# A spectral mixing kernel: the second DFT stage gets a stationary table, and the second layer is transposed

### What is the reference?

```python
Z = rfft2(x, axes=(-2, -1), norm='ortho')        # x: (4, 512, 128, 128)
Zr, Zi = ...                                     # 8 blocks of 64 channels
hr = gelu(Zr @ w1r - Zi @ w1i + b1r);  hi = gelu(Zr @ w1i + Zi @ w1r + b1i)
yr = softshrink(hr @ w2r - hi @ w2i + b2r, 0.01); yi = softshrink(hr @ w2i + hi @ w2r + b2i, 0.01)
# only the first 64 x 33 modes are taken from yr, yi; the rest stay Zr, Zi
y = irfft2(modes, s=(128, 128), norm='ortho')
return x + einsum('oc,bchw->bohw', fuse_w, y)
```

### Which lines change?

The forward half now goes in eight units of 64 channels. `s1` results are kept as an fp32r hi part (ScalarE) and a lo part (VectorE). `s2` has the height table as weights, split the same way, and the data as moving operand: three fp32r products for the real and three for the imaginary part, on 16 channels as soon as these are through `s1`, one pair of `s1` jobs behind. Its output has modes on partitions, so the transposes come before `l1` and not behind `l2`. `l2` has the hidden values as weights and gives its output transposed; VectorE adds the bias, ScalarE rectifies both signs out of SBUF, VectorE subtracts twice. Weights and biases are loaded at the start, and GpSimd splits the mixing weights.

```diff
+    jobs = pair(0, 0) + pair(1, 0) + s2(0, 0) + pair(2, 0) + s2(1, 0) + pair(3, 0) + s2(2, 0)
+    for u in range(LAST):
+        jobs += pair(0, u + 1) + s2(3, u) + ([("l2", 2, u - 1)] if u else [])
+        jobs += i1(0) + [("t", 0, u), ("t", 1, u)] + pair(1, u + 1) + s2(0, u + 1)
+        jobs += i1(1) + [("t", 2, u), ("l1", 0, u)] + i1(2) + [("l1", 1, u)]
+        jobs += pair(2, u + 1) + s2(1, u + 1) + i1(3) + ([] if back is None else [("i0", 0, back)])
+        jobs += [("l2", 0, u), ("l1", 2, u)] + pair(3, u + 1) + s2(2, u + 1) + [("l2", 1, u)]
+    u = LAST
+    jobs += s2(3, u) + [("l2", 2, u - 1), ("i2", 0, FIRST), ("t", 0, u), ("t", 1, u), ("i2", 1, FIRST), ("t", 2, u), ("l1", 0, u)]
+    jobs += [("i2", 2, FIRST), ("l1", 1, u), ("l2", 0, u), ("l1", 2, u), ("l2", 1, u), ("i1", 0, FIRST), ("l2", 2, u)]
...
                 elif stage == "s2":
-                        for i in range(8 if cb == 0 else min(8, KW - 8 * j)):
-                            last = mm(o, re, f_hr, start=True, stop=real_only)
-                            if not real_only:
-                                last = mm(o, im, f_hi, start=False, stop=True)
+                    for half in range(2):
+                        o = bank(n, half)[:, 0:2 * 4 * KW]
+                        for r in range(2):
+                            y_hi, y_lo = [y[:, (2 * j + half) % YB, :, r, :] for y in (Y_hi, Y_lo)]
+                            mm(o, f_hi[:, r, :], y_hi, start=(r == 0), stop=False)
+                            mm(o, f_hi[:, r, :], y_lo, start=False, stop=False)
+                            last = mm(o, f_lo[:, r, :], y_hi, start=False, stop=(r == 1))
+                elif stage == "l2":
+                    for i in range(KC):
+                        for ri in range(2):
+                            last = mm(slot(n, ri * KH, (ri + 1) * KH)[:, i * BS:(i + 1) * BS], hid[:, j % 2, i * KH:(i + 1) * KH],
+                                      mlp_w[:, u // 2, 2 + u % 2, ri * BS:(ri + 1) * BS], start=True, stop=True)
...
# ScalarE
-                    copy(bw_out(cb, S1_C * j), s1_out(n, 0), ACT.Copy).then_inc(evac["b_act"], 1)
+                    copy(y_of(Y_hi, j), both(n, 4 * R2), ACT.Copy).then_inc(evac["y_hi"], 1)
...
+                    copy(above[:, step % 2, :], q[:, step % 2, :], ACT.Relu, bias=minus_lam[:, :]).then_inc(above_ready, 1)
+                    copy(q[:, step % 2, :], q[:, step % 2, :], ACT.Relu, scale=-1.0, bias=minus_lam[:, :]).then_inc(shrunk_ready, 1)
...
# VectorE
-                    copy(bw_out(cb, S1_C * j + 4), s1_out(n, 1)).then_inc(evac["b_dve"], 1)
+                    nc.vector.tensor_tensor(y_of(Y_lo, j), both(n, 4 * R2), y_of(Y_hi, j).bitcast(fp32),
+                                            ALU.subtract).then_inc(evac["y_lo"], 1)
...
+                    nc.vector.tensor_tensor(shrink_view(q[:, step % 2, :]), shrink_view(slot(n)[:, 0:2 * LN]), b,
+                                            ALU.add).then_inc(evac["q_dve"], 1)
...
+                    nc.vector.tensor_tensor(v, shrink_view(above[:, step % 2, :]), Zt[:, unit % 2, kws, :], ALU.subtract).then_inc(pos_ready, 1)
+                    nc.vector.tensor_tensor(v, v, shrink_view(q[:, step % 2, :]), ALU.subtract).then_inc(v_ready, 1)
```

More of the change, by code:

```diff
@@ L28 @@
 NCONST = R2 + 5 * P
+UNITS = NB
 FIRST = CB - 1
+LAST = UNITS - 1
 XC = 16
 XB = 4
-X_CHUNKS = P // XC
+CHUNKS = BS // XC
 S1_C = 8
[L36 to L40, removed]
+S1_JOBS = BS // S1_C
+YB = 4
+KC = 11
+LN = KC * KH // 2
+L_JOBS = KW // KC
+T_PAIRS = (6, 6, 5)
+T_FIRST = (0, 12, 24)
 KN = KW - 1
@@ L44 @@
 EB = 4
[L48 to L55, removed]
 ETB = 3
@@ L92, in forward_jobs @@
 def forward_jobs():
[L98 to L134, removed]
@@ L135, in forward_jobs, with pair, s2, i1 @@
-    return jobs
+    def pair(k, u):
+        return [("s1", 2 * k, u), ("s1", 2 * k + 1, u)] if u < UNITS else []
+    def s2(k, u):
+        return [("s2", k, u)] if u < UNITS else []
+    jobs = pair(0, 0) + pair(1, 0) + s2(0, 0) + pair(2, 0) + s2(1, 0) + pair(3, 0) + s2(2, 0)
+    for u in range(LAST):
+        back = u // 2 - 1 if u % 2 == 0 and u else None
+        def i1(j):
+            return [] if back is None else [("i1", j, back)]
+        jobs += pair(0, u + 1) + s2(3, u) + ([("l2", 2, u - 1)] if u else [])
[3 more added lines that the diff above has]
+        jobs += [("l2", 0, u), ("l1", 2, u)] + pair(3, u + 1) + s2(2, u + 1) + [("l2", 1, u)]
@@ L138, in slots @@
+    return jobs + [("i2", n, FIRST) for n in range(FIRST + 3, len(AHEAD))]
 def slots():
@@ L161, with with_later, spectral_mix @@
 DONE = {job: n + 1 for n, job in enumerate(JOBS)}
[L165 to L170, removed]
+COUNT = {job: sum(other[0] == job[0] for other in JOBS[:n + 1]) for n, job in enumerate(JOBS)}
+def with_later(stage, name, gap):
+    steps = list(JOBS)
+    for job in JOBS:
+        if job[0] == stage:
+            n = gap(job)
+            at = JOBS.index(job) + n + 1
+            place = steps.index(JOBS[at]) if at < len(JOBS) else len(steps)
+            steps.insert(place, (name, job[1], job[2]))
+    return steps
+DVE_STEPS = with_later("l2", "v", lambda job: 0 if job[2] == LAST else 3)
+ACT_STEPS = with_later("i2", "u", lambda job: 0 if job[1] >= FIRST else 2)
+def spectral_mix(nc, xw, xp, mlp, b1, b2, fuse_t, const, out, spill):
     fp32 = mybir.dt.float32
@@ L188, in spectral_mix @@
         cst = sb("cst", [P, NCONST])
-        f_w = cst[:, 0:SN]
-        f_hr, f_hi, g_h, g_w, ident = [cst[:, R2 + P * n:R2 + P * (n + 1)] for n in range(5)]
+        f_w = cst[:, 0:SN].rearrange("p (r m) -> p r m", r=2)
+        f_h = cst[:, R2:R2 + 2 * P]
+        g_h, g_w, ident = [cst[:, R2 + P * n:R2 + P * (n + 1)] for n in range(2, 5)]
+        f_hi = sb("f_hi", [P, 2, P], fp32r)
+        f_lo = sb("f_lo", [P, 2, P], fp32r)
         g_parts = sb("g_parts", [P, 2, W], fp32r)
@@ L202, in spectral_mix @@
         xt = xbuf[:, :, :].rearrange("p n (k q) -> p n k q", k=CB)
[L204 to L211, removed]
         E_hi = sb("E_hi", [P, EB, 2 * I1_KW, P], fp32r)
         E_lo = sb("E_lo", [P, EB, 2 * I1_KW, P], fp32r)
-        e0 = sb("e0", [P, CB, HO])
-        with nc.sbuf_tensor("Bw", [P, 2, R2, P], fp32) as Bw:
-            pass
+        hid = sb("hid", [P, 2, 2 * LN])
+        q = sb("q", [P, 2, 2 * LN])
+        above = sb("above", [P, 2, 2 * LN])
+        minus_lam = sb("minus_lam", [P, 1])
         et, u_hi, u_lo = [], [], []
@@ L223, in spectral_mix @@
         u_hi.append(sb("u_hi0", [P, CB, TP], fp32r))
-        u_lo.append(sb("u_lo0", [P, CB, TP], fp32r))
-        sb("Bw_rest0", [P, P * R2 - 2 * (TH * C + CB * TP)])
+        with nc.sbuf_tensor("Y_hi", [P, YB, 2, 2, 4 * KW], fp32r) as Y_hi, nc.sbuf_tensor("Y_lo", [P, YB, 2, 2, 4 * KW], fp32r) as Y_lo:
+            pass
         et.append(sb("et2", [P, TH, C], fp32r))
         u_hi.append(sb("u_hi1", [P, CB, TP], fp32r))
+        sb("Y_rest", [P, YB * 2 * R2 * 8 - TH * C - CB * TP])
+        with nc.sbuf_tensor("Zt", [P, 2, KW, BS], fp32) as Zt:
+            pass
@@ L228, in spectral_mix @@
+        u_lo.append(sb("u_lo0", [P, CB, TP], fp32r))
+        sb("Zt_rest0", [P, KW * BS - CB * TP])
+        ot_odd = sb("ot_odd", [P, CB, TP])
+        sb("Zt_rest1", [P, KW * BS - CB * TP])
+        with nc.sbuf_tensor("modes", [P, KW, KH], fp32) as modes:
+            pass
+        u_odd = sb("u_odd", [P, CB, TP])
+        sb("modes_rest", [P, KW * KH - CB * TP])
+        with nc.sbuf_tensor("V", [P, KW, P], fp32) as V:
+            pass
         u_lo.append(sb("u_lo1", [P, CB, TP], fp32r))
@@ L239, in bw_out @@
[L239 to L246, removed]
+        sb("V_rest", [P, KW * P - 2 * CB * TP])
+        u = [fuse_raw[:, :, :], u_odd[:, :, :]]
+        ot = [ot_even[:, :, :], ot_odd[:, :, :]]
+        ps = ctx.enter_context(nc.psum_tensor("ps", [P, 8, 512], fp32))
         def bank(n, half):
@@ L249, in bank, with slot, both @@
             return ps[:, 2 * SLOT[n] + half, :]
[L251 to L255, removed]
+        def slot(n, p0=0, p1=P):
+            return ps[p0:p1, 2 * SLOT[n]:2 * SLOT[n] + 2, :].rearrange("p a n -> p (a n)")
+        def both(n, width):
+            return ps[:, 2 * SLOT[n]:2 * SLOT[n] + 2, 0:width]
@@ L409, in _, with evacuated @@
             mm = nc.tensor.matmul
-            def taken(stage, j, cb):
-                n = j + 1
-                counts = {"s1": {"b_act": n, "b_dve": n}, "s2": {"z_act": n, "z_dve": n}, "l1": {"h_act": n}, "l2": {"y_act": n},
-                          "t": {"v_act": min(n, T_JOBS - 1), "v_dve": n}, "i0": {"e0_act": n}, "i1": {"e_dve": n}, "i2": {"u_ready": n}, "mix": {}, "mix_next": {}}[stage]
-                if stage == "s2":
-                    return {"z_act": s2_count(cb, j), "z_dve": s2_count(cb, j)}
-                return {name: cb * PER[name] + v for name, v in counts.items()}
+            def evacuated(job):
+                for name in EVACUATED[job[0]]:
```

(142 more changed lines are left out.)

320 lines of the change are left out of this document (89 added, 231 removed).

### What does the profiler show before the change?

How to read it: one execution, slowest core, us unless ns; L and a number is a source line. 1 busy time by engine, 2 the same in 40 slices (tenths; PEclk the granted TensorE clock), 3 DMA queues, 4 the chain that set the end, 5 groups by cost and what they waited for, 6 DMA issues and landing times.

```text
span 476.2 us, 9827 instructions; the slowest of 8 cores (471.4 to 476.2 us)
## 1 busy us (share of the span) xinstructions
PE 446.9 (94%) x3998; PEld 364.9 (77%) x3998; DVE 293.6 (62%) x594; ACT 190.5 (40%) x368; POOL 93.1 (20%) x93
## 2 busy tenths in 40 slices
PE   2599999899999999999898899999999999999996
PEld 2597887688776887768765688888888888888885
DVE  0124536733569355686568687787777777777762
ACT  1127557435686456864596222212211211211210
POOL 2000000000001000000210244344334334334330
PEclk9989999999999999999999999999999999999999
DMA  7994646996457936786122689977777777764113
GB/s 196 298 321 168 246 151 209 298 339 268 158 198 240 339 154 181 264 274 258 48 65 110 206 223 258 314 257 250 257 242 246 261 269 227 237 217 204 80 54 132
DMA packets 49563, 103.76 MB, mean 218 GB/s; under 512 B 3056, under 2 KB 35824, under 8 KB 41584
## 3 DMA queue, kind: packets, MB, share of 16 engines
q1 hardware_dynamic: 49072, 102.08, 65.0%
q0 software_dynamic: 448, 1.06, 0.9%
HBM read 69.58 MB, written 33.55 MB: 217 GB/s over the span
## 4 chain that ended last, share of the span: by engine, by line
PE 80%; DVE 7%; DMA 5%; ACT 5%; issue 1%; SPq 1%; DVEq 0%
PE ps L448 12%; PE ps L446 12%; PE ps L447 12%; PE ps L504 10%; PE ps L471 9%; PE ps L440 6%; PE ps L488 6%; PE ps L491 6%; PE ps L540 5%; DMA xbuf<-xw 4%; ACT shrunk L615 3%; DVE E_lo L703 2%; PE ps L512 1%; DVE modes L695 1%; ACT E_hi L633 1%; DVE modes L693 1%
## 5 line engine op out<-in xcount | busy, mean ns | idle before, releaser
L446 PE MATMUL ps<-u_hi,fuse_hi 128*128 128x512 f32 x256 | 101.5, 396 | 0.5 <-DVE ot_even L749 0.5
L448 PE MATMUL ps<-u_hi,fuse_lo 128*128 128x512 f32 x256 | 101.2, 395 | 0.0
L447 PE MATMUL ps<-u_lo,fuse_hi 128*128 128x512 f32 x256 | 101.1, 395 | 0.0
L471 PE MATMUL ps<-cst,xbuf 128*64 128x66 f32 x2048 | 72.5, 232 | 16.8 <-DMA xbuf<-xw 13.4
L471 PEld LDWEIGHTS ps<-cst,xbuf 128*64 128x64 f32 x2048 | 67.6, 145 | 25.7 <-issue 19.7
L794 POOL TENSOR_TENSOR u_lo<-modes,u_hi 128x512 fp32r<-128x512 f32 x32 | 41.4, 1293 | 87.4 <-ACT u_hi L571 73.1
L794 POOL TENSOR_TENSOR u_lo<-fuse_raw,u_hi 128x512 fp32r<-128x512 f32 x32 | 41.5, 1297 | 82.8 <-ACT u_hi L571 70.5
L448 PEld LDWEIGHTS ps<-u_hi,fuse_lo 128*128 128x128 f32 x256 | 48.4, 189 | 10.7
L446 PEld LDWEIGHTS ps<-u_hi,fuse_hi 128*128 128x128 f32 x256 | 48.3, 189 | 9.2 <-DVE ot_even L749 0.7
L447 PEld LDWEIGHTS ps<-u_lo,fuse_hi 128*128 128x128 f32 x256 | 48.4, 189 | 8.7 <-issue 0.2
L571 ACT ACTIVATE u_hi<-modes 128x512 fp32r<-128x512 f32 x32 | 20.3, 633 | 80.8 <-DVE modes L676 80.8
(11 more groups left out here) (56 smaller groups left out, 518.3 us busy)
## 6 DMA issues: line engine op xcount, KB each, us to landing
xbuf<-xw SPq DMA_DIRECT2D x31, 1024.0 KB, 7.1
et<-spill SPq DMA_DIRECT2D x64, 256.0 KB, 5.5
xbuf<-xp SPq DMA_DIRECT2D x16, 1024.0 KB, 9.5
out<-ot_even SPq DMA_DIRECT2D x8, 1024.0 KB, 7.4
spill<-E_hi SPq DMA_DIRECT2D x14, 512.0 KB, 6.2
spill<-E_lo SPq DMA_DIRECT2D x14, 512.0 KB, 7.4
out<-modes SPq DMA_DIRECT2D x7, 1024.0 KB, 7.4
xbuf<-xw SPq DMA_DIRECT2D x2, 512.0 KB, 7.9
```

The lines of the kernel that those rows point to most:

```text
L446: mm(mix_out(o), w_hi, u_hi[m % 2][:, k, :], start=(k == 0), stop=False)
L447: mm(mix_out(o), w_hi, u_lo[m % 2][:, k, :], start=False, stop=False)
L448: return mm(mix_out(o), w_lo, u_hi[m % 2][:, k, :], start=False, stop=(k == CB - 1))
L471: last = mm(bank(n, i // 4)[h0:h0 + H // 2, (i % 4) * SN:(i % 4 + 1) * SN], xc[:, q % XB, c0 + i, h0:h0 + H // 2], f_w, start=True, stop=True)
```

### How fast was the old version?

| what | us |
|---|---|
| median of three runs | 475.77 (475.56 to 476.29) |
| span of the profiled execution, slowest core | 476.2 |
| TensorE busy | 446.9 |
| VectorE busy | 293.6 |
| ScalarE busy | 190.5 |
| TensorE idle in 0 to 100 us | 17.1 |
| TensorE idle in 100 to 230 us | 2.4 |
| TensorE idle in 230 to 476 us | 9.7 |
| L488 / L491 (`s2`), records | 262 / 256 |
| share of the chain that ended last: PE, DVE, DMA, ACT | 80%, 7%, 5%, 5% |

### What did the forecast say?

TensorE was taken to bound the kernel: 475.8 us, less 10 of TensorE work and 3 of fill, plus 3 for the last unit and 3 for loaded engines and slots, gives about 468.5 us, range 461 to 478.

### What happened to the run time?

Slower: a run takes 5.5% more time than it did.

The changed kernel is slower: a median of 506.32 us over five runs (499.3 to 511.87) beside 476.29 us before (475.56 to 476.67). The ratio is 1.055 (95% interval 1.048 to 1.063); it is that of the two least disturbed runs of the five, 499.3 and 506.01 us (in the second, two cores were still granted a clock of only 0.93 and 0.92), which is why it is smaller than the medians' own 1.063.

A forecast was written before the change was run, and what follows sets the result against it.

The forecast's parts named there:

- I give 3 us for that: ScalarE and VectorE at about 20 and 19 us per 26 us unit, freeing four first-stage slots in turn: 3 us lost.
- strongest way to a slower kernel: ScalarE, nearly 80% loaded, frees first-stage banks late; TensorE waits about 2 us in eight units: about 484 us; slower 0.17.
- The TensorE term of 10 us less: TensorE work: second DFT stage 12 us less, second layer 2 us more, other stages keeping their counts; net 10 us less.
- The last unit: End of forward half: no DFT stage to hide behind, five-step shrinkage chain of some 4.4 us; 3 us lost.
- The fill: TensorE idle in the first 100 us: s2 starts after 16 channels, no longer after 64, returning about 3 us.

### Why was the prediction wrong?

It forecast 468.5 us (461 to 478), that is faster by 7 us, and gave a slower kernel a chance of 0.17. The kernel is 5.5% slower (ratio 1.055, interval 1.048 to 1.063; profiled span 497.4 for 476.2 us).

**The main cause is a wait inside an engine's list, not work.** ScalarE's two rectifications read what VectorE's bias addition writes, and they stand in ScalarE's list ahead of the PSUM readings of the following jobs. While VectorE is late, ScalarE stands still with finished TensorE results behind it, VectorE in turn waits for ScalarE's hi part before it can read the lo part, and TensorE runs out of its four PSUM slots. With the rectifications replaced by two of the same size at the same places that wait for nobody (the shrinkage left out), the kernel took 474.75 us; without them 474.52 us; as it was, 499.3 us in its profiled run (ratios to the kernel before 0.996, 0.995 and 1.055). With the rectifications one job later in ScalarE's list and nothing else touched it took 486.49 us (ratio 1.020), and with the whole shrinkage on VectorE, the same results and 12 us more VectorE work, 480.04 us (1.007). VectorE is late in part because it reads a low part of each first-stage result after ScalarE has read the high part: with that result not split, and the rectifications where they were, the kernel took 488.98 us, though TensorE had more to do. With both edits it took 486.19 us; TensorE's idle time was 50.4 us with neither edit, 36.9 and 31.3 us with one, and 29.1 us with both, so the two gains are largely one and the same. The Trainium skill says in "TensorE: Matmul & The Clock Gate", section "Architectural detail: the array is 16× 32×32, not 1× 128×128", that ScalarE and VectorE are strict FIFO queues; the trace agrees, for ScalarE idled 2.98 us in front of a rectification, the last 0.9 us of them with a complete inverse result in PSUM as the next reading behind it, and read it 2.6 us after it was complete.

**The step that failed worst: "I give 3 us for that", for the loaded engines and the four slots.** It was weighed as load (20 us of ScalarE in a unit of 64 channels), and as a load it costs 0.2 us, less than the noise (474.75 for 474.52). As a chain of waits it cost about 21 us of TensorE idle (50.4 for 29.3 us). The prediction named late first-stage banks as its strongest way to a slower kernel, at 2 us a unit and 484 us; it had the engine right, ScalarE with its list in order, and both the mechanism and the size wrong, as it put the delay down to ScalarE's load. The readings that came late are those of the inverse job (8.1 us of TensorE waits in three places), of the transposes (4.6 us) and of the second stage (2.6 us).

**The TensorE term of 10 us less was mis-sized.** It was 2.5 us for each block of 128 channels. With rectifications that wait for nobody, the two middle blocks took 57.5 and 60.6 us from one block's first inverse job to the next one's, and before 59.0 and 59.0 us: on average nothing was saved. The timeline of TensorE in the changed kernel says why, beside that of before:

```profile
70.28 0.39 PE L444 MATMUL ps<-Y_hi,f_hi 128*128 128x264 f32 x1
70.51 0.28 PE L445 MATMUL ps<-Y_lo,f_hi 128*128 128x264 f32 x1
...
71.73 0.28 PE L446 MATMUL ps<-Y_hi,f_lo 128*128 128x264 f32 x1
71.94 1.50 PE L470 MATMUL ps<-mlp_w,hid 128*64 128x64 f32 x44
73.38 1.45 PE L463 MATMUL ps<-modes,mlp_w 128*128 128x352 f32 x4
74.76 2.09 PE L433 MATMUL ps<-cst,xbuf 128*64 128x66 f32 x64
```

```profile
127.30 1.45 PE L504 MATMUL ps<-modes,mlp_w 128*128 128x352 f32 x4
128.59 1.35 PE L504 MATMUL ps<-hid,mlp_w 128*128 128x352 f32 x4
```

The step from one new second-stage matmul to the next is 0.12 us, as forecast. But a job of twelve takes 1.66 us from 70.28 to 71.94 and not 1.42: its first and last steps are 0.23 and 0.21 us. The second layer takes 1.44 us a job (71.94 to 73.38), where before it took 1.27 (128.59 to 129.86, when the next first-stage job starts), and the first layer, held to be unchanged, takes 1.38 us behind it for 1.29 before. Added up over the two middle blocks, from the start of each record to the start of the next and without idle time, in us:

| two middle blocks | before | after |
|---|---|---|
| second stage | 29.6 | 26.0 |
| second layer | 15.0 | 16.9 |
| first layer | 15.2 | 16.1 |
| all of TensorE's work | 115.6 | 115.5 |
| TensorE idle | 2.4 | 14.5 |

For four blocks that makes the second stage 7 us cheaper and not 12 (59 to 52 us, where 57 to 45 was forecast), the second layer 4 us dearer and not 2, and the first layer 2 us dearer and not unchanged, so next to nothing is gained where 10 us were forecast.

**The last unit** was given 3 us of loss. From the first inverse job of block 2 to the pair of `i2` jobs behind the last inverse job the changed kernel takes 70.9 us and took 62.6 before, 8.3 us more; up to the first tile that waits for the inverse results to come back from HBM it is 9.9. With rectifications that wait for nobody the first stretch takes 63.3 us, so this too is mostly the round trip between the engines: TensorE waits 5.1 us there for the end of the shrinkage, and 0.9 us when VectorE does it alone. How much of that is the order of ScalarE's list, and how much the length of the five steps themselves, no run tells apart, as the one with the later rectifications left the last unit as it was. The clock falls in it too. The rows are windows of the changed kernel, with the granted clock as the number before the DMA share; the second is the stretch ahead of the first:

```profile
253.00:265.00 12.00, 8.96 (x58) 6.14 (x59) 9.12 (x19) 4.22 (x9) 2.54 (x2) 0.58 0.01 1
240.00:253.00 13.00, 11.52 (x202) 10.57 (x201) 8.60 (x15) 9.70 (x15) 0.00 (x0) 1.00 0.77 232
```

The granted clock was 0.58 over these 12 us, so most of them were at the lower of its two levels, 1.2 GHz, in a stretch in which TensorE was idle a quarter of the time with waits of up to 1.9 us; a second-layer job took 2.62 us there for 1.50 elsewhere. Even if all of its 9.0 us of work had run at the lower level, the full one would have given back no more than 4.5 us. The kernel with free rectifications has such a stretch as well (0.84 over 230 to 262 us), so it doesn't tell the two apart. "TensorE: Matmul & The Clock Gate" of the Trainium skill, section "HAM oscillation — how this bites in real kernels", describes such a fall between bursts of matmuls; the trace agrees in kind.

**The fill was right**, 3 us less for the start: TensorE's wait for input fell from 13.4 to 9.6 us in all, and with rectifications that wait for nobody TensorE idles 12.7 us of the first 90, for 16.0 before, and the first inverse job starts at 80.8 us instead of 85.2. In the changed kernel the waits had eaten this by then (84.8).

**What stays open.** With the rectifications one job later the kernel is still 12 us above the one without them (486.49 for 474.52 us). Of the 14.0 us between the two profiled spans 7.8 are idle time (36.9 for 29.1 us) and 6.2 are TensorE's busy time, at a granted clock of 0.986 for 0.993; that the idle part is the same round trip is argued from the 480.04 us of the shrinkage on VectorE alone, as a kernel with the rectifications several jobs later was not run. What the lower clock costs was not isolated in any run. With the first stage's result not split as well, idle time is down to 29.1 us, and what is left over the kernel without rectifications (484.1 for 471.2 us of span) is TensorE's busy time, 455.0 for 442.1 us, of which the fp32 second stage is some 10.

### What carries over to other kernels?

A step that one in-order engine can't start before another has answered must not stand in its list ahead of PSUM readings: price it by the latest moment at which the other engine answers, not by its own duration, and put it behind the readings that TensorE's slots depend on. A round trip between two evacuating engines (here a bias addition, two rectifications, two subtractions) can cost far more than doing all of it on the more loaded one (here 499.3 us for 479.1, profiled). And when TensorE stages are cut into jobs of little over a microsecond, price a job from its first start to the next job's first start, since the steps at its edges (0.2 us each here) are as large as two of those inside.

### What was not expected of the hardware?

While GpSimd splits the mixing weights, VectorE is slower. In the changed kernel's timeline the two subtractions that run beside it took 1.30 and 1.83 us, and 0.88 and 0.89 us some 9 us earlier. The first two of these rows lie before GpSimd's work (92.05 to 101.2 us), the last two in it, and the fence behind them has one row of that work.

```profile
85.09 0.88 DVE L636 TENSOR_TENSOR V<-above,Zt 128x704 f32<-128x704 f32 x1
86.00 0.89 DVE L638 TENSOR_TENSOR V<-V,q 128x704 f32<-128x704 f32 x1
94.14 1.30 DVE L636 TENSOR_TENSOR V<-above,Zt 128x704 f32<-128x704 f32 x1
95.48 1.83 DVE L638 TENSOR_TENSOR V<-V,q 128x704 f32<-128x704 f32 x1
```

```profile
94.78 1.78 POOL L715 TENSOR_TENSOR fuse_lo<-fuse_raw,fuse_hi 128x512 fp32r<-128x512 f32 x1
```

GpSimd's own subtraction takes 1.78 us there for 1.28 beside it. The Trainium skill's "GPSIMD Engine Reference" states in section "1. Specifications" that GpSimd shares SBUF interfaces with VectorE and contends with VectorE instructions that are in a two-port performance mode or have two SBUF inputs; these subtractions have two, and the trace agrees. In the kernel with the shrinkage on VectorE the clamp, with one SBUF input, took 1.41 us beside GpSimd's work and 0.52 elsewhere. Which mode the clamp ran in no row shows. No run isolated the effect, and this splitting is done once in the kernel.
